# Row scratch filled with pads in pieces during the iterations, and x loaded in the order in which it is transposed

## What was changed

The 14 pad stores of ScalarE go. The sync engine stores 32 blocks of pads once, before the first iteration, and 12 blocks in each iteration, behind the swap of chunk 7; GpSimd waits for the piece before it scatters. `x_in` has the two halves s inside the window axis w, so that TensorE reads it for the transposes directly; a load of 49 partitions writes 8 pieces of 64 floats in each where it wrote one of 512. `regroup_x`, `x_rows` and the semaphore `rows_done` go; the next load of x waits for the eight transposes.

```diff
--- before.py
+++ after.py
@@ -60,8 +60,8 @@
 PAD_ID = 1.6e7
 PICKS = ((0, 13), (13, 26), (26, 39), (39, 52), (52, 64))
 PAD_ROWS = 4
-PAD_REPEAT = 16
-PAD_LOADS = NBLOCKS * BLOCK // (128 * PAD_ROWS * PAD_REPEAT)
+PAD_STEP = 12
+PAD_FIRST = NBLOCKS - ITERS * PAD_STEP
 LATE = 36
 K_EYE = 0
 K_CENTRE = K_EYE + 128
@@ -249,7 +249,7 @@
     wr_rows = sa("wr_rows", [128, 2 * 48 + 2 * EXPERTS])
     b_r = sa("b_r", [ROWS2, 2 * EXPERTS])
     conv_m = sa("conv_m", [128, CH, PAD])
-    x_in = sa("x_in", [ROWS2, GROUP, 2, 2, 8, CH])
+    x_in = sa("x_in", [ROWS2, GROUP, 2, 8, 2, CH])
     xT = sa("xT", [128, GROUP, 4, 8, PAD])
     q_diag = sa("q_diag", [128, 2, 8, 2, PAD])
     k_sb = sa("k_sb", [128, 1, 8, TOK])
@@ -301,7 +301,6 @@
     rank_b, ones_b, own_b = (pick_b[:, k, :] for k in range(3))
     (st_used, st_blocks, st_total, st_last, st_blocks1, st_new, st_first, st_free, st_end, st_any, st_step,
      st_lo, st_hi) = (state[:, k:k + 1] for k in range(13))
-    x_rows = xo[0:ROWS2].rearrange("p (m u w s) k -> p m u w s k", m=GROUP, u=2, w=8)
     stage = xoT[:, 0:STAGED]
     w_out = xoT[:, STAGED:STAGED + 128]
 
@@ -348,7 +347,6 @@
     w1_loaded = sem("w1_loaded")
     staged_in = sem("staged_in")
     pad_made = sem("pad_made")
-    pad_stored = sem("pad_stored")
     taps_step = sem("taps_step")
     taps_saved = sem("taps_saved")
     conv_w = sem("conv_w")
@@ -358,7 +356,7 @@
 
 
     x_loaded = sem("x_loaded", 8 * GROUP, 16)
-    rows_done = sem("rows_done", 1)
+    pad_stored = sem("pad_stored", 1, 16)
     xt_mm = sem("xt_mm", 8)
     xt_done = sem("xt_done", 8)
     q_mm = sem("q_mm", CHUNKS)
@@ -475,7 +473,7 @@
                 for s in range(2):
                     for r in range(2):
                         for u in range(2):
-                            sp.dma_start(x_in[TOK * r:TOK * r + TOK, m, s, u].rearrange("p w k -> p (w k)"),
+                            sp.dma_start(x_in[TOK * r:TOK * r + TOK, m, u, :, s, :],
                                          x_v[image0 + m, s, r, u]).then_inc(x_loaded.h, 16)
 
         load(const[:], A["const"])
@@ -541,15 +539,26 @@
                     sp.dma_start(v_all[to, row:row + 8, :].rearrange("p (q j) k -> p q j k", j=2)[:, :, j, :],
                                  v_tok[fro, c % 2, :, s, :]).then_inc(v_swapped[c % 2].h, 16)
 
+        def store_pads(dst, blocks):
+
+            sp.dma_start(dst.rearrange("(p r f) c -> p r (f c)", p=128, f=PAD_ROWS),
+                         pad[:].rearrange("p f c -> p (f c)").unsqueeze(1)
+                         .broadcast_to([128, blocks, PAD_ROWS * RW])).then_inc(pad_stored.h, 16)
+
+        later = rows_dram[PAD_FIRST * BLOCK:].rearrange("(n p) c -> n p c", p=PAD_STEP * BLOCK)
+
         def iteration(i, following):
 
-            sp.wait_ge(rows_done.h, rows_done.upto(i, 1))
+            sp.wait_ge(xt_mm.h, xt_mm.upto(i, 8))
             load_x((i + 1 if following else i) * GROUP)
             for c in range(1, CHUNKS):
                 swap_values(i, c)
+            store_pads(later[bass.ds(i, 1)].rearrange("a p c -> (a p) c"), PAD_STEP)
             swap_values(i, CHUNKS)
 
         swap_values(0, 0)
+        sp.wait_ge(pad_made.h, PRIME + 2)
+        store_pads(rows_dram[0:PAD_FIRST * BLOCK], PAD_FIRST)
         with sp.Fori(0, ITERS - 1) as i:
             iteration(i, True)
         iteration(ITERS - 1, False)
@@ -621,18 +630,7 @@
 
             pool.sem_inc(passed.h, 1)
 
-        def copy(out, src):
-
-            return nc.gpsimd.tensor_scalar(out, src, 1.0, 1.0, ALU.mult, ALU.mult)
-
-
-
-
         def heads_of_k(i, c):
-            if c % CHUNKS:
-                pool.wait_ge(vh_done.h, vh_done.upto(i, c))
-            else:
-                pool.wait_ge(rows_done.h, rows_done.upto(i, 1 + c // CHUNKS))
             pool.wait_ge(k_done.h, k_done.upto(i, c + 1))
 
             pool.wait_ge(s_mm.h, s_mm.upto(i, 4 * (c - 1)))
@@ -654,18 +652,6 @@
                                                    halfmask[:, j:j + 1], 1.0, ALU.mult, ALU.mult)
             last.then_inc(vh_done.h, 1)
 
-        def regroup_x(i, ahead):
-
-            pool.wait_ge(vh_done.h, vh_done.upto(i, CHUNKS * ahead))
-            pool.wait_ge(x_loaded.h, x_loaded.upto(i, 8 * GROUP * (1 + ahead)))
-
-            pool.wait_ge(xot_mm.h, xot_mm.upto(i, CHUNKS * ahead))
-            settle()
-            for m in range(GROUP):
-                for s in range(2):
-                    last = copy(x_rows[:, m, :, :, s, :], x_in[:, m, s])
-            last.then_inc(rows_done.h, 1)
-
         def put_rows(c, n):
 
             col = column_of(c, n)
@@ -692,19 +678,14 @@
                     scatter(i - 1, LATE + 4 * (c - 1), LATE + 4 * c)
                     pool.wait_ge(described.h, described.upto(i, LATE + CHUNKS - 8 * CHUNKS + 4 * c))
             pool.wait_ge(vh_done.h, vh_done.upto(i, CHUNKS))
-            scatter(i, 0, LATE // 2)
-            pool.wait_ge(described.h, described.upto(i, CHUNKS + LATE // 2))
-            regroup_x(i, 1)
-            pool.wait_ge(rows_done.h, rows_done.upto(i, 2))
-            scatter(i, LATE // 2, LATE)
+            pool.wait_ge(pad_stored.h, pad_stored.upto(i, 1))
+            scatter(i, 0, LATE)
             pool.wait_ge(described.h, described.upto(i, CHUNKS + LATE))
             heads_of_k(i, CHUNKS)
             heads_of_v(i, CHUNKS)
 
-        regroup_x(0, 0)
         heads_of_k(0, 0)
         heads_of_v(0, 0)
-        pool.wait_ge(pad_stored.h, PRIME + 16 * PAD_LOADS)
         pool.wait_ge(prepared.h, PRIME + PREP_STEPS)
         pool.wait_ge(vh_done.h, vh_done.upto(0, 1))
         settle()
@@ -716,6 +697,7 @@
             iteration(i, True)
         pool.wait_ge(vh_done.h, vh_done.upto(ITERS, 1))
         scatter(ITERS - 1, LATE, 8 * CHUNKS)
+        pool.wait_ge(pad_stored.h, pad_stored.upto(ITERS, 1))
         scatter(ITERS, 0, 8 * CHUNKS)
         end_of_phase1(pool)
 
@@ -736,12 +718,6 @@
 
     @block.scalar
     def _(act):
-        act.wait_ge(x_loaded.h, x_loaded.upto(0, 8 * GROUP))
-        act.wait_ge(pad_made.h, PRIME + 2)
-        pad_v = rows_dram.rearrange("(n p r f) c -> n p r (f c)", p=128, r=PAD_REPEAT, f=PAD_ROWS)
-        for n in range(PAD_LOADS):
-            act.dma_start(pad_v[n], pad[:].rearrange("p f c -> p (f c)").unsqueeze(1)
-                          .broadcast_to([128, PAD_REPEAT, PAD_ROWS * RW])).then_inc(pad_stored.h, 16)
         act.wait_ge(dve_zeroed.h, PRIME + 2)
         act.wait_ge(zeroed.h, PRIME + 3)
         act.wait_ge(prepared.h, PRIME + PREP_STEPS)
@@ -1036,9 +1012,6 @@
             o = bank(6 + u % 2)[:, 0:4 * 34].rearrange("p (h j d) -> p h j d", h=HEADS, j=2)
             nc.vector.reciprocal(rden[:, u % 2], o[:, :, :, HD]).then_inc(rden_done.h, 1)
             dve.wait_ge(rden_done.h, rden_done.upto(i, u + 1))
-            if u == 0:
-
-                dve.wait_ge(xt_mm.h, xt_mm.upto(i, 8))
             nc.vector.tensor_tensor(
                 xo[:, 2 * u:2 * u + 2, :].rearrange("p j (h d) -> p h j d", h=HEADS), o[:, :, :, 0:HD],
                 rden[:, u % 2].unsqueeze(3).broadcast_to([128, 4, 2, HD]), ALU.mult).then_inc(o_done.h, 1)
@@ -1604,7 +1577,7 @@
         def turn_x(i, ahead, n):
             m, u, wh = n // 4, (n // 2) % 2, n % 2
             if n == 0:
-                pe.wait_ge(rows_done.h, rows_done.upto(i, 1 + ahead))
+                pe.wait_ge(x_loaded.h, x_loaded.upto(i, 8 * GROUP * (1 + ahead)))
                 if ahead:
                     pe.wait_ge(sq_done[2].h, sq_done[2].upto(i, CHUNKS))
             if n == 2 and ahead:
@@ -1613,7 +1586,7 @@
                 pe.wait_ge(xt_done.h, xt_done.upto(i, 8 * ahead + n - 3))
             for w in range(4):
                 last = nc.tensor.transpose(bank(n % 4)[:, ROWS2 * w:ROWS2 * w + ROWS2],
-                                           x_rows[:, m, u, 4 * wh + w].rearrange("p s k -> p (s k)"),
+                                           x_in[:, m, u, 4 * wh + w].rearrange("p s k -> p (s k)"),
                                            ident[0:ROWS2, 0:ROWS2])
             last.then_inc(xt_mm.h, 1)
 
```

## The computation

```python
v = ALPHA * v + shortcut                       # shortcut: x itself, by heads
attn = softmax(einsum('bnqd,bnkd->bnqk', q, k) * HD ** -0.5)
x_spa = 0.25 * (attn @ v + c3 + c5 + c7)       # depthwise 3x3, 5x5, 7x7 of v
xo = BETA * x_spa + v
xo = layernorm(THETA * (silu(xo @ ffn_in_w.T) @ ffn_out_w.T) + xo) * ln_g + ln_b
t = t + scan(tanh(xp_t + h @ W_hh.T))(norm(t))
# mixture of 8 experts, the best 2 of each token
probs = softmax(norm(t) @ Wr + br); top_p, top_idx = top_k(probs, 2)
out = t + sum(weights * (gelu(xn @ W1[e] + b1[e]) @ W2[e] + b2[e]))
```

## The kernel as it stood

| | us |
|---|---|
| time, median of 3 runs (lowest to highest) | 5737.68 (5725.86 to 5770.21) |
| time of the profiled execution | 5724.37 |
| its span | 5722.5 |
| TensorE busy | 4387.4 (77%) |
| VectorE busy | 2939.1 (51%) |
| GpSimd busy | 2640.1 (46%) |
| ScalarE busy | 2341.0 (41%) |

### Profiler output for the unedited kernel

One profiled execution on the slowest core, in us unless ns is written; L12 is line 12 of the kernel. 1 busy time (PEld: TensorE's weight loads), 2 busy tenths in 40 slices (PEclk: granted clock), 3 DMA queues, 4 the chain that ended last, 5 costly groups with the idle time before them and its releaser, 6 DMA issues.

```text
span 5722.5 us, 103392 instructions
## 1 busy us (share of the span) xinstructions
PE 4387.4 (77%) x30247; PEld 2934.5 (51%) x30247; DVE 2939.1 (51%) x7318; ACT 2341.0 (41%) x4511; POOL 2640.1 (46%) x3113
## 2 busy tenths in 40 slices
PE   1877878878788787887877878775387877887776
PEld 1655646556465564654745647452244444444443
DVE  2554535545355463554635546343266666666655
ACT  0443443434434344343443433432255555555554
POOL 2333445334453344533445334453455555555555
PEclk9988989889899898998989989886688888888888
DMA  8010100101001010010100101100111221121111
GB/s 259 18 24 12 33 26 20 30 13 33 26 20 29 13 33 26 20 29 13 33 26 21 30 10 33 28 19 11 41 57 56 56 56 56 57 56 56 56 48 27
DMA packets 357078, 215.73 MB, mean 38 GB/s; under 512 B 228927, under 2 KB 330736, under 8 KB 356642
## 3 DMA queue, kind: packets, MB, share of 16 engines
q1 hardware_dynamic: 264002, 125.70, 8.8%
q0 software_dynamic: 63744, 53.26, 3.2%
q10 hardware_dynamic: 28896, 31.20, 1.7%
HBM read 91.63 MB, written 89.93 MB: 32 GB/s over the span
## 4 chain that ended last, share of the span: by engine, by line
PE 41%; DVE 17%; another core or an unknown queue 16%; issue 13%; ACT 6%; DVEq 3%; ACTq 2%; POOL 1%; POOLq 1%; DMA 0%; SPq 0%
PE banks L1500 4%; PE banks L1470 4%; PE banks L1715 3%; PE banks L1791 3%; PE banks L1546 3%; PE banks L1482 2%; DVE mx L1026 2%; DVEq L1346 2%; PE banks L1532 2%; PE banks L1510 2%; ACTq L743 2%; DVE weighed L1384 2%; PE banks L1535 2%; PE banks L1573 2%
## 5 line engine op out<-in xcount | busy, mean ns | idle before, releaser
L672 POOL DMA_INDIRECT rows_scratch<-rows,pos_u x1096 | 1068.3, 975 | 934.3 <-DVEq L1274 517.7
L728 POOL DMA_INDIRECT out_y<-orow,ids x896 | 924.1, 1031 | 726.6 <-issue 659.3
L1791 PE MATMUL banks<-xs,wst 128*128 128x512 f32 x1792 | 592.3, 484 | 294.8 <-DVE bst L1348 185.3
L641 POOL TENSOR_SCALAR k_heads<-k_sb,const 128x392 f32<-128x392 f32 x516 | 303.9, 602 | 1050.8 <-ACT k_sb L772 946.0
L923 ACT ACTIVATE g<-banks,bst 128x512 f32<-128x512 f32 x896 | 587.5, 689 | 204.7 <-PE banks L1791 94.2
L778 ACT ACTIVATE probs<-probs 128x392 f32<-128x392 f32 x512 | 273.6, 536 | 907.9 <-DVE probs L1030 774.7
L1791 PEld LDWEIGHTS banks<-xs,wst 128*128 128x128 f32 x1792 | 395.8, 232 | 406.5 <-ACT g L923 185.3
L1470 PE MATMUL banks<-k_heads,q_diag 128*128 128x196 f32 x2048 | 501.2, 370 | 74.0 <-issue 31.5
L1802 PE MATMUL banks<-g,w2st 128*64 128x512 f32 x1792 | 454.3, 629 | 0.0
L652 POOL TENSOR_SCALAR v_heads<-v_tok,const 128x256 f32<-128x256 f32 x516 | 265.5, 536 | 349.5 <-DVE v_tok L1019 315.2
L1546 PE MATMUL banks<-lnw,const 128*64 128x196 f32 x1536 | 233.2, 385 | 235.7 <-issue 125.8
(11 more groups left out here) (237 smaller groups left out, 8029.9 us busy)
## 6 DMA issues: line engine op xcount, KB each, us to landing
v_all<-v_tok SPq DMA_DIRECT2D x516, 64.0 KB
rows_scratch<-pad ACTq DMA_DIRECT2D x14, 2176.0 KB, 20.5
rl<-rows_scratch SPq DMA_DIRECT2D x224, 136.0 KB
w2st<-in_W2pair SPq DMA_DIRECT2D x224, 128.0 KB
x_in<-in_x SPq DMA_DIRECT2D x272, 98.0 KB
rows_scratch<-rows,pos_u POOLq DMA_INDIRECT x1096
out_y<-orow,ids POOLq DMA_INDIRECT x896
w2st<-in_b2pair SPq DMA_DIRECT2D x224, 0.5 KB
```

Source lines behind the costliest of these rows:

```text
L641: last = nc.gpsimd.tensor_scalar(k_heads[:, c % 2, :, h, :], k_sb[:, 0], headmask[:, h:h + 1], 1.0, ALU.mult, ALU.mult)
L672: nc.gpsimd.indirect_dma_start(rows_dram, bass.IndirectOffsetOnAxis(ap=pos_u[:, col:col + 1], axis=0), rows[:, col, :], None, bounds_check ...
L728: nc.gpsimd.indirect_dma_start(out_rows, bass.IndirectOffsetOnAxis(ap=ids[:, k % 4, r:r + 1], axis=0), orow[:, k % 4, r, :], None, bounds_ ...
L1791: last = mm(bank(j), wst[:, k % 2, side, part, 128 * m:128 * m + 128], xs[:, k % 2, :], start=(part == 0), stop=(part == 1))
```

## Measured

Run time went up by 1.8%.

| | before | after |
|---|---|---|
| time, median (lowest to highest), us | 5738.09 (5718.09 to 5770.21), 10 runs | 5841.13 (5824.76 to 5853.42), 10 runs |
| span of the profiled execution, us | 5722.5 | 5837.6 |
| ratio to before, 95% interval | | 1.0177 (1.0156 to 1.0197) |
| first convolution matmul, us | 229.3 | 175.5 |
| mean iteration, last 15, us | 237.8 | 248.5 |

The change makes the kernel slower by 103 us. The last four lines are taken from the timelines; the gaps are counted from the first convolution to the last transposes of x. The kernel is 54 us ahead at the first convolution and loses 10.7 us in every iteration after it, 8.5 of them in the feed-forward stage.

What follows compares the result with a forecast made beforehand. The prediction took ScalarE's pad stores to bound the start: 65 us gained at most, 20 given back, 45 left, and almost nothing from the iterations. 5737.7 - 45 = about 5692 us, range 5655 to 5740.

Steps and rivals of the forecast that it cites:

- The start: Before the first iteration: without ScalarE's pad stores, its work starts 65 us earlier at most; 20 given back, 45 left.
- The x load in 256-byte pieces: Sync engine's queue, each iteration: sixteen issues, 15.3 us before, take 24 us at most and nothing waits.
- The regrouping: On GpSimd, in the iterations: GpSimd idles 50.7 us before the next k_heads, so removing it saves almost nothing.
- The strongest way to a slower end: Sync queue: 256-byte issues cost 47 us for fourteen, chunk 3 waits some 5 us in 16 iterations; about 5800 us.
- The pad pieces in the iterations: Sync engine's queue, each iteration: issued behind chunk 7's swap, first used an iteration later; no time entered in the sum.

## Looking back

### Why the prediction was wrong

The prediction was 5692 us, 45 us faster, with a range of 5655 to 5740; the kernel took 5841.13 us, 103 us slower. The main cause: taking out the regrouping of x joined two trains of 18 scatters of GpSimd, with a pause of 5.4 us between them, into one of 36, and once such a train is some 10 us long, the semaphores by which TensorE reports its matmuls are raised late, up to 35 us after the matmul, so that ScalarE stands still for 5 to 13 us at a time, and the others with it. The stage from the first feed-forward matmul to the recurrence took 74.4 us instead of 65.9 in each of 16 iterations. With three useless memsets in the place of the regrouping, and all else as changed, the kernel took 5712.42 us, 129 us less.

- **The start: right in kind, and a little under-sized.** The prediction said that without ScalarE's pad stores the weights are in at about 40 us, ScalarE starts at about 46, conv_m's issues take 20 us, and that 45 of 65 us stay, after 20 are given back to the sync engine's queue. Measured: 39.62, 46.81 and 20.12 us. The x loads took 28.65 us instead of 24, but the 32 pad blocks took 0.61 us to issue and not 15, and v_tok of chunk 3 came at 104.00 us, not 115, after a wait of 8.76 us. The first convolution is 53.8 us earlier, and with only the pads moved to the sync engine, x load and regrouping as before, the kernel is 50 us faster (5692.08 against 5742.55 us).
- **The x load in 256-byte pieces: right.** The prediction allowed it 24 us of issuing in an iteration and said that nothing waits. It took 15.74 us (15.29 before), and nothing waited. The row that it called chunk 3's, at 1118.81 us, was chunk 4's: chunk 3's v_tok of that iteration was at 1105.08, and that leaves room as well.
- **The regrouping: the step that failed.** The prediction said that it lies on GpSimd, which idles 50.7 us before the next k_heads, and so its removal "saves almost nothing". That is true of GpSimd's own time. It left out what GpSimd's work between two trains does for the others: without it TensorE's semaphores are held up for longer. The trace of before had it on show: ScalarE idle 5.2 and 8.3 us with no releaser in the profile, both from 10 us or more after a train's first scatter, and at work again in the middle of the regrouping. With only the new x load and without the regrouping, the pads stored by ScalarE as before, the kernel took 5877.35 us against 5733.9, +143 us; 16 iterations of 8.2 us more in the feed-forward stage (74.1 against 65.9) are 131 of them.
- **The strongest way to a slower end: near in time by luck, wrong in kind.** It was given 5800 us, for issues of the x load at conv_m's rate under contention, 47 us for fourteen. They were issued at a third of that, 0.98 us each, and three memsets between the scatters, with the same x load, took the loss away.
- **The pad pieces in the iterations: right, that they hold up nothing large.** Between the transposes of x and the convolution the changed kernel takes 126.5 us against 124.0, and all six other variants profiled show 125.9 or more, among them one without any pad piece in the iterations (125.9). With single profiles, and 38 us between the fastest and the slowest of 13 runs of the kernel before, this isn't settled.

What stays open is what holds TensorE's semaphores up. The scatters' data isn't it: in the changed kernel, from 1210 to 1220 us, in the midst of a stall, the DMA engines were busy 7.9% of the time with them, and each scatter's packets came in a burst of their own. Nor is it the fetching of instructions as far as the records show it: one packet of that kind falls into the 45 us of the train, at 1196.57 us, and none from 1197 to 1262 us, in which all four stalls lie. The Trainium skill, SBUF — State Buffer, section "SBUF: two separate sides", says that PE, ScalarE and VectorE's own ports never wait on anyone, and that only a pair of ports that VectorE shares with GpSimd can block. The trace agrees as far as PE goes: its matmuls of 1206.29 and 1207.14 us ran while its semaphores for those of 1199.63 and 1200.12 were still to be raised. So by that rule the SBUF ports aren't the cause; no run here shows what is. Nor was it tried whether the scatters of phase two, to `out_y`, do the same; ScalarE's L906 idles 350.6 us there with no releaser in the changed kernel.

### What to carry to other kernels

An engine with idle time to spare can still set the pace of the others by how densely it issues: before work is taken out from between indirect transfers of GpSimd, look at whether the others idle without a releaser some 10 us into a train of them, and whether the semaphore that they wait for was raised long after the matmul that raises it. If they do, don't close the gaps but widen them, up to the point where GpSimd itself comes too late: one scatter in 2.37 us in place of one in 1.27 took this kernel from 5841 to 5391 us, with nothing else changed but the memsets and waits that space them. And where a change has two halves, cost each by what stood next to it, not only by its own busy time; here the pads gave 50 us and the regrouping's removal cost 143.

### What the runs showed of the hardware

- Beside indirect scatters of GpSimd (98 rows of 272 bytes each, 0.96 us of GpSimd, one in 1.27 us) TensorE's semaphores are raised late, in the order of its matmuls: up to 14.3 us in trains of 18, and up to 35.2 us in trains of 36. In the kernel before and the changed one the first gap of over 2 us in all of PE, VectorE and ScalarE began 8 to 19 us after a train's first scatter, and in the changed kernel the last one ended 3 to 6 us after the last scatter. GpSimd isn't slowed: its scatters stay 1.27 us apart. Beside the trains of four in the attention stage of the changed kernel some of TensorE's semaphores were late too: that of the matmuls of 568.52 us, which ended at 568.80, was raised at 573.39, 4.6 us later. At one in 2.37 us nothing of it was seen in the 38 us of the feed-forward stage, where the longest way from a matmul pair to its tanh was 0.2 us.
- The standing still costs TensorE's clock too. The four variance matmuls behind the stall of 19.4 us took 0.92 us, later in the stage 0.55. Granted clock, of full speed 2.4 GHz (the lower level is 1.2), over the whole stage: windows of the changed kernel and of that with the scatters spaced (us, busy time and count by engine, PEclk, DMA share, GB/s):

```profile
1193.00:1267.00 74.00, 41.96 (x152) 19.30 (x150) 16.69 (x30) 22.87 (x47) 32.20 (x34) 0.77 0.05 13
```

```profile
1075.00:1115.00 40.00, 36.99 (x155) 17.67 (x154) 18.06 (x31) 23.20 (x47) 22.52 (x32) 0.96 0.04 11
```

  Nearly the same matmuls (152 and 155) took 42.0 us of PE at 0.77 and 37.0 at 0.96.
- Issue time followed the state of the queue more than the number of pieces. A pad store of 1632 KB took the sync engine 0.61 us to issue in the iterations, and one of 4352 KB at the start 0.61 us too, while one of 2176 KB took ScalarE some 7.3 us amid the fourteen of before. Sixteen x loads took 15.29 us with pieces of 2,048 bytes and 15.74 us with 256; right behind the store of 4352 KB they took 25.23 and 28.65 us.
